# Row sums of a cross attention's softmax, shared between ScalarE and VectorE

### What is the reference?

```python
def _attn(xq, xc, Wq, Wk, Wv, Wo, bo):
    q = (xq @ Wq).reshape(B, N, HEADS, D_HEAD)
    k = (xc @ Wk).reshape(B, S, HEADS, D_HEAD)
    v = (xc @ Wv).reshape(B, S, HEADS, D_HEAD)
    scores = jnp.einsum('bnhd,bshd->bhns', q, k) * scale
    attn = jax.nn.softmax(scores, axis=-1)
    out = jnp.einsum('bhns,bshd->bnhd', attn, v).reshape(B, N, HEADS * D_HEAD)
    return out @ Wo + bo
...
x = _attn(_ln(x, g1, b1), _ln(x, g1, b1), Wq1, Wk1, Wv1, Wo1, bo1) + x
x = _attn(_ln(x, g2, b2), context, Wq2, Wk2, Wv2, Wo2, bo2) + x
x = _geglu_ff(_ln(x, g3, b3), Wp, bp, Wf, bf) + x
```

### What was edited?

In a cross attention's slot, the exponents of the two heads with e = 0 are now written with an accumulated sum, each into its own element of `row_sum`. VectorE's sum is cut to the two heads with e = 1. The reciprocal still takes all four, and nothing else is changed. The self attentions keep what they did (their pp is 0).

```diff
@@ exps, on ScalarE
                         minus_max = neg_max[:, n % NR, e, pp:pp + 1]
-                        if is_own(r):
+                        if is_own(r) or e == 0:
                             last = act.activation(part, bank, ACT.Exp, bias=minus_max, scale=1.0,
-                                                  accum_out=row_sum[:, n % NR, e, 0:1])
+                                                  accum_out=row_sum[:, n % NR, e, pp:pp + 1])
                         else:
                             last = act.activation(part, bank, ACT.Exp, bias=minus_max, scale=1.0)
@@ normalise, on VectorE
                     part = p[:, n % NP, :, 0:2 * KP].rearrange("q e (p k) -> q e p k", p=2)[:, :, :, 0:SK]
-                    dve.tensor_reduce(row_sum[:, n % NR], part, AX.X, ALU.add).then_inc(sums_done, 1)
+
+                    dve.tensor_reduce(row_sum[:, n % NR, 1], part[:, 1], AX.X, ALU.add).then_inc(sums_done, 1)
                     dve.wait_ge(sums_done, n + 1 - QT * own_outputs(r, 0))
                     dve.reciprocal(r_sum[:, n % NR], row_sum[:, n % NR]).then_inc(recip_done, 1)
```

### Where does the old version spend its time?

One profiled execution on the slowest core, in us unless ns is written; L12 is line 12 of the kernel. 1 busy time (PEld: TensorE's weight loads), 2 busy tenths in 40 slices (PEclk: granted clock), 3 DMA queues, 4 the chain that ended last, 5 costly groups with the idle time before them and its releaser, 6 DMA issues.

```text
span 1209.0 us, 20007 instructions
## 1 busy us (share of the span) xinstructions
PE 1130.8 (94%) x7168; PEld 580.8 (48%) x7168; DVE 846.4 (70%) x1828; ACT 782.9 (65%) x1772; POOL 105.0 (9%) x171
## 2 busy tenths in 40 slices
PE   4799999999898898999999999989999999998976
PEld 2334343445454444555544654445455456554533
DVE  4888889856573586666776786756757686886753
ACT  3277767777657576677577666766757775775530
POOL 6110111111122010000000000000000000000000
PEclk9999999999999999999999999999999999998998
DMA  3312231213300000000000000000000000000000
GB/s 100 98 42 53 59 81 37 81 29 85 85 19 2 1 1 1 2 1 1 1 1 1 2 1 1 1 1 10 1 1 1 1 1 2 1 1 1 10 0 18
DMA packets 17481, 25.10 MB, mean 21 GB/s; under 512 B 5352, under 2 KB 9448, under 8 KB 17000
## 3 DMA queue, kind: packets, MB, share of 16 engines
q1 hardware_dynamic: 15912, 22.00, 7.0%
q0 software_dynamic: 1472, 1.82, 0.5%
HBM read 7.72 MB, written 1.05 MB: 7 GB/s over the span
## 4 chain that ended last, share of the span: by engine, by line
PE 81%; DVE 8%; ACT 6%; issue 2%; POOL 1%; DMA 1%; SPq 0%; ACTq 0%; DVEq 0%; POOLq 0%
PE ps_a L983 14%; PE ps_o L1027 10%; PE ps_g L768 9%; PE ps_o L959 7%; PE ps_b L997 6%; PE ps_a L938 4%; PE ps_b L915 4%; PE ps_o L1031 4%; PE ps_g L778 3%; PE ps_g L801 3%; PE ps_g L894 3%; PE ps_g L872 3%; PE ps_b L1006 2%; DVE neg L1375 2%; PE ps_a L915 2%
## 5 line engine op out<-in xcount | busy, mean ns | idle before, releaser
L1386 DVE TENSOR_REDUCE neg_max<-ps_a 128x2 f32<-128x1024 f32 (+1 forms) x192 | 207.3, 1080 | 105.2 <-PE ps_a L983 105.1
L1103 ACT ACTIVATE p_t<-ps_a 128x512 f32<-128x512 f32 (+1 forms) x384 | 207.8, 593 | 93.5 <-PE ps_a L938 91.0
L1148 ACT ACTIVATE p_t<-ps_b 128x512 f32<-128x512 f32 x320 | 177.8, 602 | 89.9 <-PE ps_b L997 41.2
L983 PE MATMUL ps_a<-k,q 64*128 64x512 f32 (+1 forms) x1024 | 198.3, 484 | 2.4 <-ACT p L1127 2.4
L1127 ACT ACTIVATE p<-ps_a,neg_max 128x512 f32<-128x512 f32 x256 | 175.2, 702 | 2.7 <-DVE neg_max L1386 2.3
L997 PE MATMUL ps_b<-ident_r,p_r 128*128 128x128 f32 x1024 | 129.6, 271 | 0.1
L997 PEld LDWEIGHTS ps_b<-ident_r,p_r 128*128 128x128 f32 x1024 | 98.7, 141 | 61.2 <-issue 55.9
L768 PE MATMUL ps_g<-h_t,w 128*128 128x512 f32 x214 | 123.6, 660 | 4.3 <-DVE q_parts L1329 2.8
L983 PEld LDWEIGHTS ps_a<-k,q 64*128 64x128 f32 x1024 | 76.0, 187 | 101.6 <-issue 85.3
L1027 PE MATMUL ps_o<-p_t,v 128*64 128x512 f32 x512 | 124.4, 607 | 0.0
L1397 DVE TENSOR_SCALAR p<-p,r_sum 128x512 f32<-128x512 f32 x256 | 117.5, 501 | 4.5
(11 more groups left out here) (154 smaller groups left out, 1500.3 us busy)
## 6 DMA issues: line engine op xcount, KB each, us to landing
q<-q_parts SPq DMA_DIRECT2D x128, 64.0 KB, 2.1
k<-k_parts SPq DMA_DIRECT2D x64, 64.0 KB, 2.0
w<-wimg_dram SPq DMA_DIRECT2D x2, 1024.0 KB, 5.1
k<-k_parts SPq DMA_DIRECT2D x64, 19.2 KB, 1.8
w<-wimg_dram SPq DMA_DIRECT2D x1, 1088.0 KB, 5.3
xs<-x_dram POOLq DMA_DIRECT2D x4, 256.0 KB, 4.2
out_dram<-xs SPq DMA_DIRECT2D x4, 256.0 KB, 2.2
w<-wimg_dram SPq DMA_DIRECT2D x1, 960.0 KB, 5.1
```

The lines of the kernel that those rows point to most:

```text
L983: last = pe.matmul(ps_a[:, 2 * (n % 2) + e, nk * pp:nk * pp + nk], q1[64 * e:64 * e + 64, par, pp, 128 * i:128 * i + 128], k1[64 * e:64 * ...
L1103: act.activation(p_t[0:kn, m % NPT, 2 * pp + e, :], ps_a[0:kn, bank_exp(r, n), :], ACT.Exp).then_inc(exp0_done[e], 1)
L1148: act.activation(p_t[:, 2 * par + half, :, cols], ps_b[:, half, :].rearrange("k (n q) -> k n q", n=4), ACT.Copy).then_inc(pt_copied, 1)
L1386: dve.tensor_reduce(neg_max[:, n % NR, :, 0:np_], ps_a[:, banks, 0:np_ * nk].rearrange("q e (p k) -> q e p k", p=np_), AX.X, ALU.max, nega ...
```

### How long did it take before?

| | before |
|---|---|
| median of 3 runs | 1209.2 us (1207.9 to 1211.2) |
| profiled execution, and its span | 1210.8 us, 1209.0 us |
| busy over the span: TensorE, VectorE, ScalarE | 1130.8, 846.4, 782.9 us |
| busy from 1035 to 1097 us (cross attentions): the same | 61.8, 52.5, 42.2 us of 62 |
| busy from 1143 to 1158 us (end of the last one): the same | 11.5, 14.1, 8.8 us of 15 |
| mean granted clock of TensorE over the span | 0.984 |

### What was predicted before the run?

The prediction took TensorE to set the pace in the second layer's cross attentions, with VectorE carrying the chain only at the last run's end. It summed 1209.2 - 1.8 = 1207.4 us, range 1204.8 to 1211.0.

### What happened to the run time?

New time over old: 0.9967, so close to no change.

| | before | after |
|---|---|---|
| median, 20 runs each | 1210.9 us (1205.5 to 1217.4) | 1207.8 us (1202.3 to 1209.7) |
| ratio of the times | | 0.9967, 95% interval 0.9954 to 0.9981 |
| span of the profiled execution | 1209.0 us | 1203.9 us |
| mean granted clock in it | 0.984 | 0.986 |

The kernel became 0.33% faster: by 3.1 us in the medians, by 2.3 to 5.6 us over the interval. One execution of the kernel before, beside the later experiments, took 1664.9 us at a mean granted clock of 0.57, and it is left out of every number here.

A forecast was written before the change was run, and what follows sets the result against it.

The forecast's parts named there:

- TensorE sets the pace, so nearly all of VectorE's 21 us is off the path: Second layer's cross attentions: TensorE busy 61.8 of 62 us, so VectorE's 64 x 0.32 = 21 us saves almost no time.
- A halved sum takes 460 ns, 0.32 us less: VectorE's sum in each of 64 slots: 783 ns for 616 numbers becomes about 460 ns for 308.
- ScalarE pays 0.11 to 0.22 us for each accumulated sum: Two sums a cross-attention slot, 0.2 to 0.45 us; ScalarE rises from 42.2 to 46 to 50 of 62 us.
- Seven sums lie on the chain at the end, and 1.8 us of their 2.2 are kept: End of last run: six sums from 1143 to 1158 us, one at 1129.7; 7 x 0.32 = 2.2 us, 1.8 counted.
- The strongest other side: ScalarE empties the shared bank later and TensorE waits for it, 1213.8 us: Query and value evictions delayed, TensorE waiting 0.2 us in half of 64 slots; chance of slower by over 0.3%: 0.11.

### Why the prediction came out as it did

The main cause: the gain comes from the end of the last cross attention, where VectorE, not TensorE, carries the chain of waits. With the change made in that cross attention alone the kernel took 1206.8 us against 1210.8 (ratio 0.9969, 0.9952 to 0.9985); with the change in the three others it took 1210.6 us (ratio 1.0008, 0.9992 to 1.0024). From VectorE's product at 1129 us to its last reciprocal of that cross attention it is 1.63 us less in both kernels that have the change there. The measured 3.1 us of the medians (2.3 to 5.6 us over the interval) is about twice that; the rest goes with TensorE's clock, and its cause is not settled.

The prediction named 1207.4 us, and 1207.8 us was measured, partly by luck: it started from 1209.2 us, the median of three runs, where 20 runs of the kernel before gave 1210.9, and it forecast 1.8 us of saving where 3.1 were measured. The two misses nearly cancel. It gave a chance of 0.72 to a change within 0.3% and 0.17 to a gain beyond that; the ratio is 0.9967, just beyond. Step by step:

- **TensorE sets the pace, so nearly all of VectorE's 21 us is off the path.** Right. VectorE shed 5.9 us between 1035 and 1097 us and TensorE stayed at 61.9 of 62; 48 of the 64 slots gave nothing when changed alone.
- **A halved sum takes 460 ns, 0.32 us less.** Right: it fell from 783 to 463 ns. The straight line through two sizes of the maximum served for the sum.
- **ScalarE pays 0.11 to 0.22 us for each accumulated sum.** Mis-sized, too high: 0.09 us, as four exponents take 1.41 us instead of 1.23. ScalarE was busy 44.8 of 62 us, under the forecast 46 to 50. That it doesn't matter was right: with ScalarE's sums added and VectorE's full sum kept, VectorE's end of the last cross attention moved by 0.02 us, and with VectorE's sum cut alone it came 1.63 us earlier, as with both.
- **Seven sums lie on the chain at the end, and 1.8 us of their 2.2 are kept.** The size was near and the count wrong. The chain of before has five sums between 1143 and 1157.6 us, not six, and one about 1130. Four of the five give 1.30 us and the one at 1130 gives 0.33, together 1.63. The fourth in time, at 1153.70 us, gave nothing, not because TensorE or ScalarE took over but because the product behind it ends with GpSimd (see below): the reciprocal between them gained its 0.32 us, and the product took 1.27 us instead of 0.95.
- **The strongest other side: ScalarE empties the shared bank later and TensorE waits for it, 1213.8 us.** It didn't come: TensorE stayed full from 1035 to 1097 us, and ScalarE's sums added alone gave a ratio of 1.0012 (0.9991 to 1.0032).
- **What the sum left out: the clock.** TensorE's time lost to the low clock (one minus the mean granted clock, times the time) averaged 19.0 +/- 0.4 us over the 44 runs of the three kernels with the shorter end (the change, the change in the last cross attention alone, and VectorE's sum cut without ScalarE's), and 21.4 +/- 0.3 us over 152 runs of the kernel before and the six test kernels without it. A straight line through each kernel's times against their clocks, read at a clock of 0.983, gives 1209.4 us for the kernel before (35 runs), 1208.3 for the change and 1207.9 with the change in the last cross attention alone: 1.2 to 1.6 us at equal clock, the size of the chain's saving. So about 2 us more go with the clock, which lost less in all three kernels with the shorter end (18.9 to 19.1 us) than in any other (20.6 to 22.3); by what way the shorter end does that, no run shows. Two theories for it were tried. Putting the last MLPs 1.7 us later with added TensorE work left the loss at 21.2 us, and 3.5 us later at 21.4; an earlier place, as the change gives, wasn't tried alone. That TensorE idles less at the end of the last cross attention is neither shown nor excluded: with its gaps there filled by two added products the loss was 20.6 +/- 1.1 us, with VectorE's chain made 1.6 us longer 22.3 +/- 0.8.

### What carries over to other kernels?

Relief of an engine that isn't the bottleneck is worth what it is worth on the chain of waits. Here that was only a short stretch at the end of a phase, 1129 to 1157 us, where the other work that kept TensorE full had run out. Read that stretch by itself, count the pieces on its chain, and make the change there alone: 16 of 64 slots had all of the gain here. A single pair of profiles can differ by three times what the chain saves (5.1 us against 1.6 here), so match instructions one by one and see in which stretch the distance grows, before believing the span.

### What did the runs show of the hardware that was not expected?

A product on VectorE waited for GpSimd. In the kernel after, GpSimd's bias addition and VectorE's normalising product (two inputs in SBUF) overlap:

```profile
1151.48 1.27 POOL L719 TENSOR_TENSOR xs<-xs,w 128x512 f32<-128x512 f32 x1 [2.20 <-DVE xn L1358]
...
1152.03 1.27 DVE L1407 TENSOR_TENSOR p<-p,r_sum 128x512 f32<-128x512 f32 x1
```

The product takes 0.69 us when alone and 1.27 us here, and ends 0.55 us after GpSimd's end at 1152.75. In the kernel before the product started later against GpSimd, and ended the same 0.55 us behind GpSimd's end at 1155.05:

```profile
1153.78 1.27 POOL L719 TENSOR_TENSOR xs<-xs,w 128x512 f32<-128x512 f32 x1 [2.53 <-DVE xn L1358]
...
1154.65 0.95 DVE L1406 TENSOR_TENSOR p<-p,r_sum 128x512 f32<-128x512 f32 x1
```

So in that slot the end hangs on GpSimd, whose start is set by the layer norm ahead of it, and the 0.32 us that the sum saved just before were spent waiting. With VectorE made to sum two heads a second time in the last five slots the other case shows: there the product starts at 1154.32 us, as GpSimd ends (1154.34), and takes 0.69 us. The Trainium skill, SBUF — State Buffer, section "Who interferes with whom", states that a VectorE instruction with two SBUF inputs contends with a GpSimd instruction that reads SBUF; by that rule, the trace agrees with its 1.27 us beside 0.69.

The times spread by more than the change is worth, and they go with TensorE's clock. In 35 runs of the kernel before single times went from 1205.1 to 1217.2 us, with mean granted clocks from 0.987 to 0.975: the slower the clock, the longer the time, 0.97 us for each 0.001 by a straight line through them. In the ten profiles the last 38 to 41 us took one of two lengths, about 2.4 us apart, both with and without the shorter sums.
